# A reordered opening, an inner product in plain fp32 and a stencil by matrix products, in a four-stage kernel on one core

## The chip, the core and the metric

The kernel runs on one core of one Trainium2 chip. A core has TensorE (matrix products; the profile shows them as PE and the loading of their stationary operand as PEld), VectorE (DVE), ScalarE (ACT), GpSimd (POOL) and SyncE (SP), which here only issues transfers. ScalarE can issue transfers too (ACTq in the rows; SyncE's are SPq). The measure is the time of one execution on the device in microseconds; less is better.

## The reference, cut to what matters

The input x has 32 sequences of 128 tokens by 512 features, all in fp32. Four residual stages follow one another:

```
# 0: a score per token, a masked softmax over tokens, a mix of the tokens
attn_in = tanh(x @ W1a + b1a);  scores = attn_in @ v      # W1a is 512 x 128
p = softmax(where(mask, scores, -1e30));  x = x + (p @ x) / cnt
# 1: an adapter chosen by an index for each sequence, then a layer norm
z = relu(x @ Wd + bd);  y = x + z @ Wu + bu
x = x + (y - mean(y)) * rsqrt(var(y) + eps) * g + b
# 2: a stencil over the 128 x 512 plane of each sequence, with three numbers per sequence
x = x + zX * lap_x(x) + zY * lap_y(x) + zR * x * (1 - x)  # reflecting edges
# 3: a two-layer network, 512 -> 2048 -> 512; the last 128 output columns use an expert chosen by an index
x = x + concat(gelu(x @ W1 + b1) @ W2 + b2, gelu(x @ W1 + b1) @ We[i] + be[i])
```

## The kernel before, in words

Two sequences make a pair; there are 16 pairs (`NPAIR`). Work is written in steps p = 0 to 15. Step p runs the two-layer network of pair p on TensorE and, woven between its products, the front (stages 0 to 2) of pair s = p + 1. The hidden width is cut in 16 pieces t. Each t has `mlp_in` (12 products into `h_ps`), a gelu on ScalarE (`hidden`), a split of its result on ScalarE and VectorE, and `mlp_out` (6 products into the two banks `acc`), written one t later. A last `mlp_out` runs after step 15. The front of pair 0 stands alone, in a part called `opening` that every engine has.

Each engine runs its own list in the order in which it is written; semaphores join the lists (`wait_ge`, `then_inc`). There is no scheduler.

The accurate products are made from splits. A value is cut into a rounded part (type fp32r, `_hi`, made by a copy on ScalarE) and the rest (`_lo`, made by a subtraction on VectorE), and the product is the sum of three products of parts. The weights w1 and w2 with the experts are split once, in the opening and in step 0: `split_weights_hi(w)` on ScalarE makes two parts of piece w, `split_w1_lo(w)` and `split_w2_lo(w)` on VectorE the others. A piece needs the transfer of its group, `w_in[w // 2]`, and `_lo` lies in the memory of the raw weights. Elsewhere some products take plain fp32 operands. The inner product of stage 0 (`x @ W1a`, into `sc`, for both sequences of a pair) is plain for pairs 0 and 1. For pairs 2 to 15 it is made of 12 products of parts; for it ScalarE copies the whole of the turned input (`split_xT`, 128 x 1024) and VectorE subtracts (at the end of a step), and at t = 6 of step 0 both split W1a.

The opening's front of pair 0 goes: the inner product, tanh, the score product; penalties and tables made on VectorE from small inputs (`cols`, `pt_i`); maximum, exponentials, `soft`; the weights turned on TensorE and copied by ScalarE; `mix_projected` and `plain_pool`; `base`, `plain_up`, `moments`, `normalise` (it gives x2 in `xt`); `reaction` on ScalarE and `react` on VectorE. Then the stencil: the sum of the left and right neighbours is made by GpSimd (`neighbours`, into `ya`), the two edge columns by VectorE, `add_columns` adds zX times that, TensorE multiplies x2 by a matrix `lap` for the rows, and VectorE adds zY times that product. The result x3 is turned (`turn_x3`), split (`split_turned`), and then `mlp_in` of step 0 starts. Fillers (`keep_busy`) run small products on TensorE between these pieces.

SyncE issues nearly all loads: inputs of the opening, tables and adapters of the first three sequences (a number read from `idx` says which adapter; SyncE waits for `idx`, reads it and then issues), and the weights by groups 0 to 7. ScalarE issues a few small ones at its start.

## Time and profile before

| what | value |
|---|---|
| three runs of the kernel before | median 889.74 us (889.64 to 890.98) |
| the profiled execution: its own time | 891.44 us |
| its span, first to last instruction | 889.4 us |
| busy share: TensorE, VectorE, ScalarE, GpSimd | 98%, 71%, 52%, 12% |
| mean granted TensorE clock | 0.998 |
| chain that ended last | TensorE 93%, VectorE 4%, issue 1%, SyncE's queue 1% |

The span is the time between the first and the last instruction of the profiled execution. The own time of that execution is 2.0 us longer. The chain that ended last is followed back from the last instruction: where TensorE holds 93% of it, other engines matter only in the remaining stretches.

### The profile page before, as it was taken

The numbers are of one execution on the slowest core, as the hardware profiler recorded it, in microseconds if no ns is written. First come the engines' busy times: TensorE is split into PE (matmuls) and PEld (weight loads), VectorE is DVE, ScalarE is ACT, GpSimd is POOL, SyncE is SP. The second block draws the span as 40 slices with busy tenths as digits, with TensorE's granted clock in tenths as the row PEclk, the third lists the DMA queues.
The fourth block names the chain that finished last, engine by engine and source line by source line (L and its number), as shares of the span: only waits on it lengthen the run. The fifth ranks groups of instructions, "written<-read, shape, count | busy, mean of one in ns | idle before, by whom it ended". The sixth has DMA issues, their size and how long they took to land.

```text
span 889.4 us, 18877 instructions
## 1 busy us (share of the span) xinstructions
PE 871.8 (98%) x5574; PEld 786.8 (88%) x5574; DVE 627.7 (71%) x1322; ACT 465.9 (52%) x1000; POOL 105.6 (12%) x144
## 2 busy tenths in 40 slices
PE   7898999999999999999999999999999999999998
PEld 5777899999998999999999999998989999999897
DVE  4979768577686867768587786857767686776721
ACT  2476555556455454645555554464555555554432
POOL 1111100111110011100111110011110111110100
PEclk9999999999999999999999999999999999999999
DMA  8976355453635536354453734546354453633300
GB/s 247 346 210 193 100 152 152 122 153 112 187 109 140 161 114 187 100 165 142 123 143 117 195 106 137 153 123 178 102 169 136 124 154 111 199 107 102 107 1 24
DMA packets 150550, 126.74 MB, mean 143 GB/s; under 512 B 17336, under 2 KB 118328, under 8 KB 150524
## 3 DMA queue, kind: packets, MB, share of 16 engines
q1 hardware_dynamic: 150088, 126.35, 48.2%
q8 instruction: 12, 0.20, 0.1%
q10 hardware_dynamic: 436, 0.08, 0.1%
q14 instruction: 14, 0.11, 0.0%
HBM read 102.26 MB, written 8.39 MB: 124 GB/s over the span
## 4 chain that ended last, share of the span: by engine, by line
PE 93%; DVE 4%; issue 1%; SPq 1%; ACT 0%; DMA 0%; DVEq 0%; ACTq 0%
PE h_ps L956 40%; PE acc L973 39%; PE turn L988 3%; PE sc L1085 2%; PE wide L1005 1%; PE sc L999 1%; PE wide L1013 1%; PE turn L1013 1%; PE turn L1005 1%; PE wide L1017 1%; PE wide L1015 1%; PE turn L1015 1%; PE turn L1017 1%; PE sc L984 1%; DVE w2e_lo L710 0%
## 5 line engine op out<-in xcount | busy, mean ns | idle before, releaser
L506 ACT ACTIVATE h_hi<-h_ps,cols 128x256 fp32r<-128x256 f32 x192 | 91.4, 476 | 297.0 <-PE h_ps L956 297.0
L748 DVE TENSOR_TENSOR h_lo<-h_ps,h_hi 128x256 fp32r<-128x256 f32 x256 | 108.1, 422 | 179.4 <-ACT h_ps L508 177.2
L973 PE MATMUL acc<-w2e_hi,h_hi 128*128 128x512 f32 x512 | 214.1, 418 | 4.8 <-DVE h_lo L748 4.6
L973 PE MATMUL acc<-w2e_lo,h_hi 128*128 128x512 f32 x512 | 201.2, 393 | 0.0
L973 PE MATMUL acc<-w2e_hi,h_lo 128*128 128x512 f32 x512 | 200.4, 391 | 0.0
L956 PEld LDWEIGHTS h_ps<-x3T_hi,w_hi 128*128 128x128 f32 x1024 | 155.6, 189 | 20.1 <-issue 0.3
L956 PE MATMUL h_ps<-x3T_lo,w_hi 128*128 128x256 f32 x1024 | 164.4, 283 | 0.0
L956 PE MATMUL h_ps<-x3T_hi,w_lo 128*128 128x256 f32 x1024 | 164.3, 283 | 0.0
L956 PE MATMUL h_ps<-x3T_hi,w_hi 128*128 128x256 f32 x1024 | 163.1, 282 | 0.1
L508 ACT ACTIVATE h_ps<-h_ps,cols 128x256 f32<-128x256 f32 x256 | 114.7, 448 | 55.6 <-PE h_ps L956 49.2
L956 PEld LDWEIGHTS h_ps<-x3T_lo,w_hi 128*128 128x128 f32 x1024 | 141.0, 191 | 0.0
L956 PEld LDWEIGHTS h_ps<-x3T_hi,w_lo 128*128 128x128 f32 x1024 | 140.8, 191 | 0.0
L973 PEld LDWEIGHTS acc<-w2e_hi,h_lo 128*128 128x128 f32 x512 | 96.2, 188 | 22.1
L973 PEld LDWEIGHTS acc<-w2e_hi,h_hi 128*128 128x128 f32 x512 | 96.8, 189 | 19.9 <-issue 5.4
L715 DVE TENSOR_TENSOR w2e_lo<-w2e_raw,w2e_hi 128x512 fp32r<-128x512 f32 x120 | 106.2, 885 | 6.5 <-ACT w2e_hi L499 6.4
L973 PEld LDWEIGHTS acc<-w2e_lo,h_hi 128*128 128x128 f32 x512 | 97.0, 189 | 13.0 <-issue 0.5
L499 ACT CAST w2e_hi<-w2e_raw 128x512 fp32r<-128x512 f32 x120 | 74.5, 621 | 0.0
L460 POOL TENSOR_TENSOR res<-x,b_sb 128x384 f32<-128x384 f32 x32 | 33.0, 1030 | 317.3 <-DMA out_x<-res 302.9
L446 POOL TENSOR_TENSOR rstd<-vpe,half 128x1 f32<-128x1 f32 x32 | 18.4, 574 | 338.6 <-DVE vpe L807 338.6
L450 POOL TENSOR_TENSOR ya<-xt 128x510 f32<-128x510 f32 x32 | 33.2, 1036 | 84.3 <-DVE xt L817 84.3
L720 DVE TENSOR_TENSOR scratch<-xt,scratch 128x512 fp32r<-128x512 f32 x28 | 26.8, 959 | 20.4 <-ACT scratch L527 20.4
L746 DVE CAST h_hi<-h_ps 128x256 fp32r<-128x256 f32 x64 | 26.9, 420 | 13.1 <-ACT h_ps L508 13.1
(151 smaller groups left out, 1026.0 us busy)
## 6 DMA issues: line engine op xcount, KB each, us to landing
w2e_raw<-in_we SPq DMA_DIRECT2D x256, 128.0 KB, 2.3
scratch<-xt SPq DMA_DIRECT2D x60, 224.0 KB, 3.4
xt<-in_x SPq DMA_DIRECT2D x16, 512.0 KB, 3.6
out_x<-res SPq DMA_DIRECT2D x32, 256.0 KB, 2.1
dw_sb<-in_dw SPq DMA_DIRECT2D x31, 256.0 KB, 4.1
lnb_sb<-in_lnb SPq DMA_DIRECT2D x31, 256.0 KB, 4.2
uw_sb<-in_uw SPq DMA_DIRECT2D x31, 256.0 KB, 4.2
ub_sb<-in_ub SPq DMA_DIRECT2D x31, 256.0 KB, 3.8
```

Source lines behind the costliest of these rows:

```text
L450: pool.tensor_tensor(ya[:, j, 1:D - 1], xt[:, j, 0:D - 2], xt[:, j, 2:D], ALU.add).then_inc(nb_made, 1)
L460: pool.tensor_tensor(res[:, j, 0:SH], x3[:, j, 0:SH], b2_sb[:, :], ALU.add).then_inc(res_made, 1)
L499: act.copy(experts_of(w2e_hi, c), experts_of(w2e_raw, c)).then_inc(e_hi_made, 1)
L506: act.activation(h_hi[:, t % 2, :], h_slot(t), ACT.Gelu, bias=b1_sb[:, t:t + 1]).then_inc(hi_by_act, 1)
L508: act.activation(h_slot(t), h_slot(t), ACT.Gelu, bias=b1_sb[:, t:t + 1]).then_inc(gelu_made, 1)
L715: dve.tensor_tensor(experts_of(w2e_lo, c), experts_of(w2e_raw, c), experts_of(w2e_hi, c).bitcast(F32), ALU.subtract).then_inc(e_lo_made, 1)
L720: dve.tensor_tensor(wide_lo[j], source, wide_hi[j].bitcast(F32), ALU.subtract).then_inc(wide_lo_made[j], 1)
L746: dve.tensor_copy(h_hi[:, t % 2, :], h_slot(t)).then_inc(hi_by_dve, 1)
L748: dve.tensor_tensor(h_lo[:, t % 2, :], h_slot(t), h_hi[:, t % 2, :].bitcast(F32), ALU.subtract).then_inc(h_lo_made, 1)
L956: last = pe.matmul(h_slot(t), w[:, c, t * P:(t + 1) * P], v[:, c, :], start=(c == 0 and i == 0), stop=(c == DC - 1 and i == 2))
L973: last = pe.matmul(acc[j][:, :], v[:, t % 2, j * P:(j + 1) * P], w[:, t, cols], start=(t == 0 and i == 0), stop=(t == HC - 1 and i == 2))
L988: last = pe.matmul(dst, xT_v[:, c, j * P:(j + 1) * P], adapter(2 * s + j)[0][:, c, :], start=(c == 0), stop=(c == DC - 1))
```

## The change

Six things are changed.

- SyncE's opening no longer loads W1a; ScalarE's queue does, ahead of the two index rows. SyncE loads the turned input, then `pt_i` and `cols` (which ScalarE issued before). The input x and weight group 0 come later: x behind the two adapters, group 0 behind all tables of the first two sequences.
- ScalarE's opening splits weight pieces 0 and 1 after the bottleneck of stage 1, not before the copies; it makes two matrices, `rows_z` = zY times `lap` and `cols_z` = zX times the identity; and piece 4 is split in the opening instead of at t = 0 of step 0.
- The stencil of sequence 0 of pair 0 is made on TensorE: five products into `acc[0]` (one with `rows_z`, two of 511 columns and two of one column with `cols_z`). GpSimd's neighbour sum, the edge columns and one VectorE addition go for that sequence.
- VectorE's opening makes the `_lo` parts of piece 0 at its end, between and after the two `split_turned`.
- The inner product is plain fp32 for all pairs; the splits of the turned input and of W1a are gone.
- One filler of the opening has one product fewer.

```diff
...
             def opening():
                 for h in range(2):
                     half_c, half_rows = slice(h * DC // 2, (h + 1) * DC // 2), slice(h * D // 2, (h + 1) * D // 2)
-                    sp.dma_start(l0_w1_raw[:, half_c, :], l0_w1[half_rows, :].rearrange("(c p) n -> p c n", p=P)).then_inc(hid_in[h], 16)
                     sp.dma_start(xT_v[:, half_c, :], xT[half_rows, 0:TOK].rearrange("(c p) n -> p c n", p=P)).then_inc(hid_in[h], 16)
-                load_x(0)
+                sp.dma_start(pt_i, pt.rearrange("a n -> (a n)").partition_broadcast(P)).then_inc(pt_in, 16)
+                sp.dma_start(cols[:, :], cols_src).then_inc(cols_in, 16)
                 sp.wait_ge(idx_in, 32)
                 e = [index(0, 0)]
                 load_down(e[0], 0, 0)
                 e.append(index(0, 1))
                 load_down(e[1], 1, 1)
-                load_shared(0)
-                for j in range(2):
-                    load_down_bias(e[j], j, j)
-                es = [index(1, j) for j in range(2)]
-                for j in range(2):
-                    load_expert(0, j, es[j], w_in[0])
+                load_x(0)
                 load_norm_bias(e[0], 0, 0)
                 load_up(e[0], 0, 0)
+                for j in range(2):
+                    load_down_bias(e[j], j, j)
                 load_norm_bias(e[1], 1, 1)
                 load_up(e[1], 1, 1)
                 load_up_bias(e[0], 0, 0)
                 load_up_bias(e[1], 1, 1)
                 load_gain(e[0], 0, 0)
                 load_gain(e[1], 1, 1)
+                es = [index(1, j) for j in range(2)]
+                load_weights(0, es)
                 load_weights(1, es)
                 e.append(index(0, 2))
                 sp.wait_ge(u_done, 2)
@@ -473,7 +470,6 @@
             masks()
             root(0, 0)
             root(0, 1)
-            neighbours(0, 0)
             neighbours(0, 1)
             step(0, True)
             with nc.gpsimd.Fori(1, NPAIR - 1) as p:
...
+                for h in range(2):
+                    half_c, half_rows = slice(h * DC // 2, (h + 1) * DC // 2), slice(h * D // 2, (h + 1) * D // 2)
+                    act.dma_start(l0_w1_raw[:, half_c, :], l0_w1[half_rows, :].rearrange("(c p) n -> p c n", p=P)).then_inc(hid_in[h], 16)
                 act.dma_start(idx[:, 0, :], prof).then_inc(idx_in, 16)
                 act.dma_start(idx[:, 1, :], expert).then_inc(idx_in, 16)
-                act.dma_start(cols[:, :], cols_src).then_inc(cols_in, 16)
-                act.dma_start(pt_i, pt.rearrange("a n -> (a n)").partition_broadcast(P)).then_inc(pt_in, 16)
                 act.dma_start(zxyr[:, :, :].rearrange("p a n -> p (a n)"),
                               zXYR.rearrange("a n -> (a n)").partition_broadcast(P)).then_inc(z_in, 16)
 
@@ -591,13 +582,18 @@
                 act.wait_ge(cols_in, 16)
                 attention_in(0)
                 exponentials(0)
-                copy_u(0, 0, u_of[0])
+                for j in range(2):
+                    copy_u(0, j, u_of[j])
+                for j in range(2):
+                    copy_weights(0, j, at_of[j])
+                for j in range(2):
+                    plain_bottleneck(0, j, zT_of[j])
+
+                act.wait_ge(masks_made, LAP_OPS)
+                act.wait_ge(z_in, 16)
+                act.mul(rows_z[:, :], lap, zy[:, 0:1]).then_inc(stencil_made, 1)
+                act.mul(cols_z[:, :], ident[:, :], zx[:, 0:1]).then_inc(stencil_made, 1)
                 split_weights_hi(0)
-                copy_u(0, 1, u_of[1])
-                for j in range(2):
-                    copy_weights(0, j, at_of[j])
-                for j in range(2):
-                    plain_bottleneck(0, j, zT_of[j])
                 split_weights_hi(1)
                 act.wait_ge(tab, TAB_OPS)
                 reaction(0, 0)
@@ -606,15 +602,13 @@
                 split_turned(0, 0)
                 split_turned(0, 1)
                 split_weights_hi(3)
+                split_weights_hi(4)
 
             def step(p, front):
                 s = p + 1
-                more = front and not (isinstance(s, int) and s == NPAIR - 1)
                 first = isinstance(p, int) and p == 0
                 for t in range(HC):
                     hidden(p, t)
-                    if first and t == SPLIT_L0_AT:
-                        act.copy(l0_w1_hi[:, :, :], l0_w1_raw[:, :, :]).then_inc(l0_hi_made, 1)
                     if front and t == 0:
                         attention_in(s)
                     if front and t == 1:
@@ -635,18 +629,14 @@
                             split_up(s, j)
                         if t == STEADY["q"][j]:
                             reaction(s, j)
-                    if first and t + 4 < HC:
+                    if first and 0 < t and t + 4 < HC:
                         split_weights_hi(t + 4)
                     if experts_at(t, SPLIT_EXPERTS):
                         ahead, c = experts_at(t, SPLIT_EXPERTS)
                         if (ahead and front) or not (ahead or first):
                             split_experts_hi(p + ahead, c)
-                if front:
-                    split_turned(s, 0)
-                if more:
-                    split_xT(s + 1)
-                if front:
-                    split_turned(s, 1)
+                for j in range(2 if front else 0):
+                    split_turned(s, j)
 
             opening()
             step(0, True)
...
@@ -856,38 +847,40 @@
                 scores(0)
                 setup_stencil()
                 soft(0)
+                for j in range(2):
+                    base(0, j)
+                for j in range(2):
+                    moments(0, j)
+                for j in range(2):
+                    normalise(0, j)
+                react(0, 0)
+                dve.wait_ge(react_made, 1)
+                dve.wait_ge(lap_done, 1)
+                dve.tensor_tensor(x3[:, 0, :], acc[0][:, :], x3[:, 0, :], ALU.add).then_inc(x3_made, 1)
+                react(0, 1)
+                dve.wait_ge(react_made, 2)
+                dve.wait_ge(edge_made, 1)
+                dve.wait_ge(nb_made, 1)
+                dve.scalar_tensor_tensor(x3[:, 1, :], ya[:, 1, :], zx[:, 1:2], x3[:, 1, :],
+                                         ALU.mult, ALU.add).then_inc(v_made, 1)
+                dve.wait_ge(v_made, 1)
+                dve.wait_ge(lap_done, 2)
+                dve.scalar_tensor_tensor(x3[:, 1, :], acc[1][:, :], zy[:, 1:2], x3[:, 1, :],
+                                         ALU.mult, ALU.add).then_inc(x3_made, 1)
+                split_turned(0, 0)
                 split_w1_lo(0)
+                split_turned(0, 1)
                 split_w2_lo(0)
-                for j in range(2):
-                    base(0, j)
-                for j in range(2):
-                    moments(0, j)
-                for j in range(2):
-                    normalise(0, j)
-                for j in range(2):
-                    react(0, j)
-                    add_columns(0, j)
-                    dve.wait_ge(lap_done, j + 1)
-                    dve.scalar_tensor_tensor(x3[:, j, :], acc[j][:, :], zy[:, j:j + 1], x3[:, j, :],
-                                             ALU.mult, ALU.add).then_inc(x3_made, 1)
-                for j in range(2):
-                    split_turned(0, j)
                 for w in (1, 2):
                     split_w1_lo(w)
                     split_w2_lo(w)
 
             def step(p, front):
                 s = p + 1
-                more = front and not (isinstance(s, int) and s == NPAIR - 1)
                 first = isinstance(p, int) and p == 0
                 for t in range(HC):
                     if t == 0 and not first:
                         add_residual(p - 1)
-                    if first and t == SPLIT_L0_AT:
-                        dve.wait_ge(l0_hi_made, 1)
-                        dve.wait_ge(hid_done, 2)
-                        dve.tensor_tensor(l0_w1_lo[:, :, :], l0_w1_raw[:, :, :], l0_w1_hi[:, :, :].bitcast(F32),
-                                          ALU.subtract).then_inc(l0_lo_made, 1)
                     hidden(p, t)
                     if front and t == 0:
                         penalties(s)
...
@@ -1055,12 +1045,18 @@
                 for j in range(2):
                     pe.wait_ge(base_made, j + 1)
                     plain_up(0, j)
-                pe.wait_ge(masks_made, LAP_OPS)
-                for j in range(2):
-                    keep_busy(vrep[:, :], (14, 4)[j])
-                    pe.wait_ge(x2_made, j + 1)
-                    pe.wait_ge(z_made, 2)
-                    pe.matmul(acc[j][:, :], lap, xt[:, j, :], start=True, stop=True).then_inc(lap_done, 1)
+                keep_busy(vrep[:, :], 14)
+                pe.wait_ge(stencil_made, 2)
+                pe.wait_ge(x2_made, 1)
+                pe.wait_ge(z_made, 2)
+                pe.matmul(acc[0][:, :], rows_z[:, :], xt[:, 0, :], start=True, stop=True)
+                for to, source in ((slice(1, D), slice(0, D - 1)), (slice(0, D - 1), slice(1, D)),
+                                   (slice(0, 1), slice(1, 2)), (slice(D - 1, D), slice(D - 2, D - 1))):
+                    last = pe.matmul(acc[0][:, to], cols_z[:, :], xt[:, 0, source], start=False, stop=True,
+                                     skip_group_check=True)
+                last.then_inc(lap_done, 1)
+                pe.wait_ge(x2_made, 2)
+                pe.matmul(acc[1][:, :], lap, xt[:, 1, :], start=True, stop=True).then_inc(lap_done, 1)
                 for j in range(2):
                     keep_busy(vrep[:, :], (5, 3)[j])
                     turn_x3(0, j)
@@ -1072,18 +1068,10 @@
                     pe.wait_ge(th_made, s)
                     pe.wait_ge(z_made, 2 * s)
                     need(pe, side_lo_made[1], 2 * (s - SPLIT_FROM))
-                    if isinstance(p, int) and p == 0:
-                        pe.wait_ge(xT_in, 16)
-                        for c in range(DC):
-                            last = pe.matmul(sc[:, 0, :], l0_w1_raw[:, c, :], xT_v[:, c, :], start=(c == 0),
-                                             stop=(c == DC - 1))
-                    else:
-                        pe.wait_ge(xT_lo_made, p)
-                        pe.wait_ge(l0_lo_made, 1)
-                        for c in range(DC):
-                            for i, (w, v) in enumerate(((l0_w1_hi, xT_hi), (l0_w1_hi, xT_lo), (l0_w1_lo, xT_hi))):
-                                last = pe.matmul(sc[:, 0, :], w[:, c, :], v[:, c, :], start=(c == 0 and i == 0),
-                                                 stop=(c == DC - 1 and i == 2))
+                    pe.wait_ge(xT_in, 16 * s)
+                    for c in range(DC):
+                        last = pe.matmul(sc[:, 0, :], l0_w1_raw[:, c, :], xT_v[:, c, :], start=(c == 0),
+                                         stop=(c == DC - 1))
                     last.then_inc(hid_done, 1)
                 if t == 1:
                     score(s)
```

The list that SyncE runs first, before. `l_w_raw` is W1a, `xT_raw` the turned input, TENSOR_LOAD reads the index, `dw_sb` and `res` are the adapters of sequences 0 and 1, `xt` is x:

```order
L328 DMA l_w_raw<-in_l_w 128x2x128
L329 DMA xT_raw<-in_xT 128x2x256
L328 DMA l_w_raw<-in_l_w 128x2x128
L329 DMA xT_raw<-in_xT 128x2x256
L230 DMA xt<-in_x 128x2x512
L223 TENSOR_LOAD idx
L223 ISA x2
L246 ISA
L246 DMA dw_sb<-in_dw 128x4x128
```

The same place after:

```order
L326 DMA xT_raw<-in_xT 128x2x256 x2
L327 DMA b_sb<-in_pt 128x32
L328 DMA cols<-in_cols 128x18
L221 TENSOR_LOAD idx
L221 ISA x2
L244 ISA
L244 DMA dw_sb<-in_dw 128x4x128
L221 TENSOR_LOAD idx
L221 ISA x2
L244 ISA
L244 DMA res<-in_dw 128x4x128
L228 DMA xt<-in_x 128x2x512
```

W1a left this list, `pt_i` (`b_sb<-in_pt`) and `cols` came in, and x moved from ahead of the index to behind both adapters.

ScalarE's opening from the exponentials to the reaction, before. `w_hi` and `w2e_hi` are the rounded parts of a weight piece, `th` the copy of a projection (and later z), `prob` the softmax weights:

```order
L520 ACTIVATE prob,esum<-prob,nmax 128x128 x2
L533 COPY th<-turn 128x128
L488 CAST w_hi<-w_raw 128x4x128
L491 CAST w2e_hi<-w2e_raw 128x640
L533 COPY th<-h_ps 128x128
L538 COPY prob<-small 128x128
L538 COPY prob<-h_ps 128x128
L562 ACTIVATE th<-sc,db_sb 128x128
L562 ACTIVATE th<-acc,db_sb 128x128
L488 CAST w_hi<-w_raw 128x4x128
L491 CAST w2e_hi<-w2e_raw 128x640
L568 ACTIVATE x<-xt,qb,nzr 128x512 x2
```

And after, from the second copy of a projection:

```order
L529 COPY th<-h_ps 128x128
L534 COPY prob<-small 128x128
L534 COPY prob<-h_ps 128x128
L558 ACTIVATE th<-sc,db_sb 128x128
L558 ACTIVATE th<-acc,db_sb 128x128
L594 ACTIVATE rows_z<-b_sb,zxyr 128x128
L595 ACTIVATE cols_z<-ident,zxyr 128x128
L484 CAST w_hi<-w_raw 128x4x128
L487 CAST w2e_hi<-w2e_raw 128x640
L484 CAST w_hi<-w_raw 128x4x128
L487 CAST w2e_hi<-w2e_raw 128x640
L564 ACTIVATE x<-xt,qb,nzr 128x512 x2
```

The first two weight casts stood between the two copies into `th`; now all four stand behind z, with the two new matrices ahead of them, and directly ahead of the reaction.

VectorE's opening from the last pieces of the layer norm to the splits, before. `ya` holds the norm and later the neighbour sum, `xt` is x2, `x` is x3:

```order
L821 TENSOR_SCALAR ya<-xt 128x2
L812 SCALAR_TENSOR_TENSOR ya<-ya,mv,w2e_raw 128x512
L817 SCALAR_TENSOR_TENSOR xt<-ya,rstd,x 128x512
L821 TENSOR_SCALAR ya<-xt 128x2
L826 TENSOR_TENSOR x<-x,xt 128x512
L833 SCALAR_TENSOR_TENSOR x<-ya,zxyr,x 128x512
L871 SCALAR_TENSOR_TENSOR x<-acc,zxyr,x 128x512
L826 TENSOR_TENSOR x<-x,xt 128x512
L833 SCALAR_TENSOR_TENSOR x<-ya,zxyr,x 128x512
L871 SCALAR_TENSOR_TENSOR x<-acc,zxyr,x 128x512
L848 TENSOR_TENSOR x3T_lo<-turn,x3T_hi 128x4x128
L848 TENSOR_TENSOR x3T_lo<-wide,x3T_hi 128x4x128
```

The same place after:

```order
L802 SCALAR_TENSOR_TENSOR ya<-ya,mv,w2e_raw 128x512
L807 SCALAR_TENSOR_TENSOR xt<-ya,rstd,x 128x512
L812 TENSOR_SCALAR ya<-xt 128x2
L817 TENSOR_TENSOR x<-x,xt 128x512
L859 TENSOR_TENSOR x<-acc,x 128x512
L817 TENSOR_TENSOR x<-x,xt 128x512
L864 SCALAR_TENSOR_TENSOR x<-ya,zxyr,x 128x512
L868 SCALAR_TENSOR_TENSOR x<-acc,zxyr,x 128x512
L839 TENSOR_TENSOR x3T_lo<-turn,x3T_hi 128x4x128
L695 TENSOR_TENSOR w_lo<-w_raw,w_hi 128x4x128
L839 TENSOR_TENSOR x3T_lo<-wide,x3T_hi 128x4x128
L700 TENSOR_TENSOR w2e_lo<-w2e_raw,w2e_hi 128x640
```

One edge row and one addition of columns (L833) are gone for sequence 0; the addition from `acc` has no scale any more (L859); the first weight piece's subtractions (L695, L700) stand by the two splits of x3.

## Rows read from the trace of the kernel before

**Rows 1.** Busy time by stretch (us, busy and count per engine, granted clock, DMA share, GB/s)

```profile
17.00:18.00 1.00, 1.00 (x3) 0.48 (x3) 0.02 (x1) 0.37 (x1) 0.00 (x0) 0.50 1.05 393
36.10:96.10 60.00, 55.43 (x338) 48.21 (x339) 51.91 (x98) 40.44 (x79) 7.26 (x8) 1.00 0.70 209
255.60:308.80 53.20, 53.20 (x347) 48.46 (x346) 38.69 (x83) 28.65 (x62) 6.42 (x8) 1.00 0.49 142
```

**Rows 2.** The chain that ended last (start, us, what)

```profile
37.76 1.73 PE sc L1078 x8
...
97.51 1.64 PE sc L1085 x12
...
257.09 1.48 PE sc L1085 x12
```

**Rows 3.** Groups of instructions (busy, mean ns; idle time before)

```profile
L1085 PE MATMUL sc<-scratch,l_w_hi 128*128 128x256 f32 x112 | 21.3, 288 | 0.0
...
L929 DVE TENSOR_TENSOR scratch<-xT_raw,scratch 128x1024 fp32r<-128x1024 f32 x14 | 17.0, 1215 | 0.0
...
L491 ACT CAST w2e_hi<-w2e_raw 128x640 fp32r<-128x640 f32 x16 | 11.7, 729 | 0.0
```

**Rows 4.** The opening in order of time (start, us, engine and line; idle before)

```profile
4.27 0.39 SPq L246 DMA_DIRECT2D dw_sb<-in_dw  x1
...
11.29 0.42 DVE L769 TENSOR_TENSOR prob<-sc,prob 128x256 f32<-128x256 f32 x1 [1.54 <-PE sc L984]
...
14.08 0.30 PE L994 MATMUL small<-ident,prob 128*128 128x128 f32 x1 [1.10 <-DVE prob L783]
...
14.92 0.62 ACT L488 CAST w_hi<-w_raw 128x512 fp32r<-128x512 f32 x1 [1.69 <-DMA w2e_raw<-in_we]
...
15.94 0.39 SPq L265 DMA_DIRECT2D w2e_raw<-in_lng  x1
...
16.54 0.60 PE L999 MATMUL sc<-prob,th 128*128 128x128 f32 x2 [1.97 <-ACT prob L538]
...
16.94 1.92 PE L1022 MATMUL wide<-xt,prob 128*128 128x512 f32 x2
...
26.01 0.75 DVE L817 SCALAR_TENSOR_TENSOR xt<-ya,rstd,x 128x512 f32<-128x512 f32 x1
...
26.84 1.04 POOL L450 TENSOR_TENSOR ya<-xt 128x510 f32<-128x510 f32 x1 [0.46 <-DVE xt L817]
26.85 0.81 ACT L568 ACTIVATE x<-xt,qb,nzr 128x512 f32<-128x512 f32 x1 [6.04 <-DVE xt L817]
26.87 1.55 DVE L812 SCALAR_TENSOR_TENSOR ya<-ya,mv,w2e_raw 128x512 f32<-128x512 f32 x1
...
29.32 1.55 DVE L826 TENSOR_TENSOR x<-x,xt 128x512 f32<-128x512 f32 x1
...
33.87 0.75 DVE L871 SCALAR_TENSOR_TENSOR x<-acc,zxyr,x 128x512 f32<-128x512 f32 x1
...
36.10 0.71 PE L956 MATMUL h_ps<-x3T_hi,w_hi 128*128 128x256 f32 x4
```

**Rows 5.** Landing times of what SyncE issued at 15.8 us, 17.8 to 18.6, 25 to 26.3

```profile
w2e_raw<-in_lng SPq DMA_DIRECT2D x1, 256.0 KB, 6.5
...
w2e_raw<-in_we SPq DMA_DIRECT2D x2, 128.0 KB, 7.6
...
w2e_raw<-in_we SPq DMA_DIRECT2D x2, 128.0 KB, 6.2
```

**Rows 6.** Step 0, from its first gelu to the wait at t = 2

```profile
38.41 0.45 ACT L508 ACTIVATE h_ps<-h_ps,cols 128x256 f32<-128x256 f32 x1
...
39.27 0.42 DVE L746 CAST h_hi<-h_ps 128x256 fp32r<-128x256 f32 x1
...
44.53 0.40 ACT L520 ACTIVATE prob<-prob,nmax 128x128 f32<-128x128 f32 x1 [1.75 <-DVE nmax L773]
...
49.38 0.47 PE L973 MATMUL acc<-w2e_hi,h_hi 128*128 128x512 f32 x1 [1.51 <-DVE h_lo L748]
```

45 lines of the change are left out of this document (19 added, 26 removed).

## The prediction

> **What bounds the kernel now.** I read the shares of the page first, then the busy time by stretch, the chain of waits, and the timeline of the two places where TensorE isn't full. In a middle step TensorE is busy for the whole 53.2 us of the stretch, VectorE for 38.7 and ScalarE for 28.7 [rows 1]. There only TensorE's own work counts; what VectorE or ScalarE is spared is worth nothing. Two stretches are of another kind. Step 0 takes 60.0 us, of which TensorE is busy for 55.4 and VectorE for 51.9 [rows 1]: there the halves of the weights are made. And before 36.10 us, where the first product of the network starts [rows 4], a single chain runs through all engines. The change touches all three, and I price them apart.
>
> **The inner product, 14 times.** The 112 products of one kind, 8 to a pair, and the 14 subtractions of the turned input say that 14 pairs use the split form [rows 3]. In the chain a split inner product holds TensorE for 1.48 us and the plain one of pair 1 for 1.73 [rows 2], as 8 instructions instead of 12. Both stand at the same place of a step, behind `mlp_in(p, 0)`. The difference, 0.25 us, comes on a full TensorE: 14 x 0.25 = +3.5 us. What it spares, ScalarE's copy and a subtraction of 1.22 us on VectorE for each pair [rows 3], lies beside TensorE's work. One trace of it shows: in step 1 the split product took 1.64 us [rows 2], 0.16 above the others, as it had to wait for its operand. That wait goes: -0.15. The sum of this part is +3.35, with bounds of +2.8 (0.2 a pair) and +3.6. The split of W1a at t = 6 of step 0 goes too; TensorE isn't waiting there, its waits on VectorE come at other t, so I take nothing, at most -0.5.
>
> **The opening, path by VectorE.** I follow what sets x3 of sequence 1, which was complete at 33.87 + 0.75 = 34.62 us; `mlp_in` started 1.48 later [rows 4]. I call the first moment T. Against before:
> - The turned weights were ready on TensorE at about 14.4 (14.08 + 0.30), but ScalarE was at that time waiting for weight group 0 and then splitting it (cast from 14.92), and copied only behind it, so `mix_projected` started at 16.54 [rows 4]. Without the casts it starts about two small copies behind the turning, at 14.75: -1.8.
> - The two small products and two `plain_pool` then ran at half the clock: 0.50 was granted from 17 to 18 us, which is 1.2 GHz [rows 1], and the first `plain_pool` took 1.92 [rows 4]. Before it fell TensorE had had two idle waits, of 1.10 and 1.97 us [rows 4]. The second goes, so I take the full clock; the two pools then cost half: -1.9.
> - GpSimd's neighbour sum of sequence 0 ran 26.84 to 27.88, and the VectorE instruction beside it took 1.55 us; the same form on sequence 0 takes about 0.75, as the neighbouring L817 does [rows 4]. That sum is gone: -0.8. The one of sequence 1 stays.
> - One addition of columns (0.75, as L871) and an edge instruction go: -0.85 in all.
> - Ahead of all of it the score addition on VectorE starts at 11.29 [rows 4]. The turned input is now issued earlier, but `cols` and `pt_i` land behind it, and VectorE's tables behind them. I take 11.3 again, with bounds of 9.8 and 12.8.
>
> So by this path T = 34.62 - 5.35 = 29.3. The five new products need about 3.1 us at the full clock (three of 512 or 511 columns at half of 1.92 each, and two that are tiny); they start with x2 of sequence 0, at 26.76 before and about 23.1 now, and end near 26.1, when VectorE asks for them. They hide, just. ScalarE's two scalings hide in its wait for weights.
>
> **The opening, path by the weights.** This wait is new. ScalarE now does both casts of pieces 0 and 1 directly ahead of `reaction`, and they need group 0, which comes behind all tables. Before, the last table (`w2e_raw<-in_lng`) was issued at 15.94 and landed 6.5 us later [rows 4, 5], at 22.4. In the new order the same bytes have to be in when group 0 is complete: inputs, adapters, x, tables, group 0. The queue is idle for some 3 us while SyncE waits for the index, but before it ran thin too. I take 22.4, with bounds of 20.5 and 25.5; group 1 landed at about 18.0 + 7.6 = 25.6 [rows 5] and should again. From there: four casts, 2 x (0.62 + 0.73) = 2.7 less overlaps, 2.6 us; `reaction` 0.81; five VectorE instructions of 0.75 [rows 3, 4] (react, add, react, columns, rows): T = 22.4 + 2.6 + 0.8 + 3.7 = 29.5. The two paths end together; I take 29.5, and `mlp_in` 1.5 later, at 31.0 for 36.10: -5.1.
>
> **What step 0 gives back.** Behind T VectorE now has two subtractions of piece 0 more; one fills its wait for the split of x3, the other costs about 0.8. ScalarE has piece 4 to cast ahead of its first gelu (+1.35, the gelu began at 38.41 [rows 6], T + 3.8); and group 2 landed before at about 25.9 + 6.2 = 32.1 [rows 5], where ScalarE would now be ready for it at 32.0. So the first gelu ends near T + 5.6 or a little later, and VectorE's cast of it, before at 39.27 = T + 4.65 [rows 6], comes 1.0 to 1.2 later. VectorE's list is full from there to the maximum, the exponentials wait for it (ScalarE idle 1.75 ahead of 44.53), and the gelu behind them is what TensorE waits for at 49.38 [rows 6]. So this place moves with it one for one: +1.1, bounds +0.4 and +1.7. From there TensorE or VectorE is full and nothing is changed but the small things above.
>
> **Sum.** -5.1 + 1.1 + 3.35 = -0.65. The profiled execution has 891.44 us, 889.40 of span and 2.04 around it; it would become 890.8. It lies 1.70 above the median of the runs, 889.74, so on that scale I predict **889.1 us**. Less than 0.2%, 1.8 us, can't be told from no change.
>
> **Rivals.**
> - *The opening is better than I price it.* If group 0 lands at 20.5, or the tables start earlier, T is set by VectorE alone: with the scores at 10.3, T = 28.3. If then ScalarE's longer list costs step 0 only 0.4, the sum is -6.3 + 0.4 + 3.35 = -2.55: 887.2. For it: the turned input is issued 1 us sooner and x no longer stands behind it. Against: both paths must improve together. 0.29.
> - *The clock falls all the same.* TensorE still idles between its projections and the turning of the weights, 1.10 us before [rows 4] and more now, as the projections may come sooner. Then the pools cost 1.9 again, T = 31.2, and the sum is -3.4 + 1.1 + 3.35 = +1.05: 890.8. 0.12.
> - *Slower: the index words come late.* They were issued first on ScalarE's queue, and the adapter's load could go out at 4.27 [rows 4]. Now they stand behind W1a's 256 KB, next to 512 KB on the other queue. I have 2 us of delay in my idle 3 us. If group 0 is 3 us later, at 25.4, ScalarE waits, T = 32.5, and the sum is -2.1 + 1.1 + 3.35 = +2.35: 892.1. It decides from about 25 us for group 0. Against it: x and group 0 no longer stand ahead of what is needed. 0.11. By the Trainium skill, "DMA: Bandwidth & Descriptors", section "Queues, rings and completion order", a transfer engine takes turns between its queues, and a semaphore's increment comes only behind every earlier write of that engine on all queues; so the second queue gains the index nothing and its word would be counted as late as W1a and the turned input. No row here shows when the index landed.
> - *The plain product costs nothing.* If spared work elsewhere let TensorE run tighter, the 3.35 would go: 885.7. TensorE shows no wait in a middle step [rows 1]. 0.04.
>
> **How the numbers follow.** My forecast has 0.42; 0.02 is left over. My own case spreads from 887.6 to 890.6, so a tenth of it falls under the 0.2% mark. Faster: 0.29 + 0.04 + 0.04 = 0.37. Slower: 0.11 and a little of the clock case, 0.12. Same: 0.51. The range from 886.9 to 891.3 leaves out the late index, the free product and the tails.
>
> **What the changed profile would show.** The plain products at 1.73 us in every step and steps of 53.4; `mlp_in` first at 31.0; clock at full from 14 to 20 us; ScalarE's first weight cast near 22.4, ended by a landing, and `reaction` directly behind the fourth; the instruction beside x2 of sequence 1 at 0.75; TensorE's wait at t = 2 about 1.1 longer. I am wrong if the clock falls, if group 0 lands after 25, if the weights turn out far from the path, or if a middle step keeps its 53.15.

## The result and the profile after

| | before, same chip | changed |
|---|---|---|
| runs | 8 | 8 |
| median, us | 890.86 (889.64 to 892.44) | 893.00 (892.37 to 893.75) |
| profiled execution, own time | 891.44 | 893.21 |
| its span | 889.4 | 891.1 |
| mean granted TensorE clock | 0.998 | 0.998 |

The ratio is 1.0024, 95% interval 1.0013 to 1.0034: slower by 2.1 us, just past what can be told from no change. The forecast was 889.1, a gain of 0.65. The kernel before itself came out 1.1 us above the three runs that were shown, so the miss on the difference is 2.8 us, of 3.9 on the scale.

Line numbers from here on are those of the changed kernel: `mlp_in` is L946, `mlp_out` L963, the inner product L1073. The page, part 1 (busy time, share, instructions) and part 4 (shares of the chain that ended last):

```profile
PE 875.3 (98%) x5516; PEld 786.5 (88%) x5516; DVE 616.0 (69%) x1305; ACT 454.4 (51%) x987; POOL 103.8 (12%) x143
...
PE 91%; DVE 3%; SPq 2%; issue 1%; DMA 1%; ACT 1%; ACTq 0%; POOL 0%; DVEq 0%
```

TensorE's share of the chain fell by 2 points, and SyncE's queue and a transfer now stand in it with 3. The chain of waits at the inner products of steps 1 and 4 (start, us, what) answers to [rows 2]:

```profile
96.38 1.73 PE sc L1073 x8
...
256.45 1.73 PE sc L1073 x8
```

And the busy time of one middle step (stretch; length, busy time of PE, PEld, DVE, ACT and POOL; clock, DMA share, GB/s) answers to [rows 1]:

```profile
253.73:307.09 53.36, 53.36 (x342) 48.41 (x341) 37.99 (x81) 27.81 (x62) 6.42 (x8) 1.00 0.47 140
```

A step takes 53.36 us for 53.15, TensorE still full. The opening, in the timeline (start, us, engine, line, operation, and in brackets the idle time before it and who ended it), answers to [rows 4]:

```profile
6.37 0.40 SPq L244 DMA_DIRECT2D dw_sb<-in_dw  x1
...
13.99 1.02 PE L1012 MATMUL wide<-xt,prob 128*128 128x512 f32 x2
...
22.23 0.75 DVE L802 SCALAR_TENSOR_TENSOR ya<-ya,mv,w2e_raw 128x512 f32<-128x512 f32 x1
22.90 0.62 ACT L484 CAST w_hi<-w_raw 128x512 fp32r<-128x512 f32 x1 [6.68 <-DMA w2e_raw<-in_we]
...
26.04 0.69 DVE L817 TENSOR_TENSOR x<-x,xt 128x512 f32<-128x512 f32 x1 [2.06 <-ACT x L564]
...
28.88 0.75 DVE L868 SCALAR_TENSOR_TENSOR x<-acc,zxyr,x 128x512 f32<-128x512 f32 x1
...
31.11 0.71 PE L946 MATMUL h_ps<-x3T_hi,w_hi 128*128 128x256 f32 x4
```

The network starts at 31.11 us for 36.10. The line at 26.04 shows what held the opening at its end: VectorE waited 2.06 us for the reaction, which stands on ScalarE behind the four casts and so behind weight group 0. The opening gives 5.0 us, and yet the end is 1.7 later. Where it went shows in step 0. From ScalarE, VectorE, TensorE and GpSimd, in order of time, to be laid beside [rows 6]:

```profile
33.31 0.62 ACT L484 CAST w_hi<-w_raw 128x512 fp32r<-128x512 f32 x1 [1.21 <-DMA w2e_raw<-in_we]
...
34.58 1.28 ACT L504 ACT_TABLE_LOAD   x1
35.87 0.45 ACT L504 ACTIVATE h_ps<-h_ps,cols 128x256 f32<-128x256 f32 x1
...
36.35 0.42 DVE L736 CAST h_hi<-h_ps 128x256 fp32r<-128x256 f32 x1 [1.26 <-ACT h_ps L504]
...
46.10 1.00 POOL L457 TENSOR_TENSOR res<-x,b_sb 128x384 f32<-128x384 f32 x1 [21.21 <-DMA b_sb<-in_b]
46.24 0.88 DVE L767 TENSOR_TENSOR den<-esum,cnt 128x2 f32<-128x2 f32 x1
46.47 0.77 PE L963 MATMUL acc<-w2e_hi,h_hi 128*128 128x512 f32 x1 [2.32 <-DVE h_lo L738]
47.36 1.36 DVE L773 SCALAR_TENSOR_TENSOR prob<-prob,rden,ident 128x128 f32<-128x128 f32 x2
48.64 0.94 DVE L695 TENSOR_TENSOR w_lo<-w_raw,w_hi 128x512 fp32r<-128x512 f32 x1
...
51.26 0.47 PE L963 MATMUL acc<-w2e_hi,h_hi 128*128 128x512 f32 x1 [0.23 <-DVE h_lo L738]
```

The chain of waits over the same stretch begins with a transfer and reaches TensorE only at 51.26:

```profile
26.38 6.91 DMA w2e_raw<-in_we
...
34.58 1.28 ACT L504
35.87 0.46 ACT h_ps L504
...
51.26 1.63 PE acc L963 x6
52.89 1.44 PE h_ps L946 x12
```

I follow the lead over the kernel before from point to point, all in the timelines:

| point | before | changed | lead |
|---|---|---|---|
| first `mlp_in` | 36.10 | 31.11 | 4.99 |
| VectorE's cast of the first gelu | 39.27 | 36.35 | 2.92 |
| `mlp_out` of piece 2 | 49.38 | 46.47 | 2.91 |
| `mlp_out` of piece 3 | 52.42 | 51.26 | 1.16 |
| `mlp_out` of piece 4 | 57.20 | 56.05 | 1.15 |

From piece 4 on the lead stays (1.15 again at the last `mlp_out` of step 0), and 14 inner products then cost 14 x 0.21 = 2.9. 2.9 - 1.15 = +1.7, the difference of the spans. The loss of lead, 3.84 us, has two places: 2.07 between the start and the first gelu, and 1.75 between pieces 2 and 3.

The first place holds the cast of piece 4 (33.31 to 34.56) and a wait of 1.21 us ahead of it for the last transfer of weight group 2, issued at 26.38 and landed 6.9 us later. In the second place GpSimd adds the output bias, as soon as b2 has landed, beside VectorE: `den` took 0.88 us, the two instructions L773 1.36 and `w_lo` 0.94, in sum 1.74 more than in the kernel before (0.15, 0.61 and 0.68), which is the loss of this place. In the kernel before GpSimd did the same at 44.64, while VectorE had a wait of 1.70 behind it in which the delay vanished. That too is a load: b2 landed 1.5 us later than before, and VectorE came 3 us earlier. So there was a suspicion: the loads of step 0 keep their times, and an opening that ends earlier runs into them.

The Trainium skill, "SBUF — State Buffer", section "SBUF: two separate sides", says that VectorE and GpSimd share one pair of ports, which one instruction holds to its end when VectorE has two operands in SBUF. The trace agrees in kind: each of the three forms above has two such operands, and they are longer by 0.3 to 0.75 us there than in the kernel before.

### The profile page after: what moved, and what is told of

The parts are those of the page before. It is cut to its first block, busy times and chain, and to the rows that moved or that the text cites. A ratio compares the mean times of both kernels' runs of the same rounds, so it can differ in the third digit from the quotient of the medians.

```text
span 891.1 us, 18702 instructions
## 1 busy us (share of the span) xinstructions
PE 875.3 (98%) x5516; PEld 786.5 (88%) x5516; DVE 616.0 (69%) x1305; ACT 454.4 (51%) x987; POOL 103.8 (12%) x143
## 4 chain that ended last, share of the span: by engine, by line
PE 91%; DVE 3%; SPq 2%; issue 1%; DMA 1%; ACT 1%; ACTq 0%; POOL 0%; DVEq 0%
PE h_ps L946 39%; PE acc L963 38%; PE turn L978 3%; PE sc L1073 3%; DMA w2e_raw<-in_we 1%; PE sc L989 1%; PE wide L1003 1%; PE turn L1003 1%; PE turn L995 1%; PE wide L995 1%; PE wide L1007 1%; PE wide L1005 1%; PE turn L1005 1%; PE turn L1007 1%; PE sc L974 1%
## 5 line engine op out<-in xcount | busy, mean ns | idle before, releaser
L963 PE MATMUL acc<-w2e_hi,h_hi 128*128 128x512 f32 x512 | 214.0, 418 | 5.8 <-DVE h_lo L738 5.7
L963 PE MATMUL acc<-w2e_lo,h_hi 128*128 128x512 f32 x512 | 201.7, 394 | 0.0
L963 PE MATMUL acc<-w2e_hi,h_lo 128*128 128x512 f32 x512 | 200.8, 392 | 0.0
L946 PEld LDWEIGHTS h_ps<-x3T_hi,w_hi 128*128 128x128 f32 x1024 | 156.9, 189 | 20.9 <-DVE w_lo L695 0.3
L946 PE MATMUL h_ps<-x3T_hi,w_hi 128*128 128x256 f32 x1024 | 165.9, 284 | 0.1
L946 PE MATMUL h_ps<-x3T_lo,w_hi 128*128 128x256 f32 x1024 | 164.5, 283 | 0.0
L946 PE MATMUL h_ps<-x3T_hi,w_lo 128*128 128x256 f32 x1024 | 164.3, 283 | 0.0
L946 PEld LDWEIGHTS h_ps<-x3T_lo,w_hi 128*128 128x128 f32 x1024 | 141.1, 191 | 0.0
L946 PEld LDWEIGHTS h_ps<-x3T_hi,w_lo 128*128 128x128 f32 x1024 | 140.8, 191 | 0.0
L963 PEld LDWEIGHTS acc<-w2e_hi,h_lo 128*128 128x128 f32 x512 | 96.5, 188 | 22.2
L963 PEld LDWEIGHTS acc<-w2e_hi,h_hi 128*128 128x128 f32 x512 | 97.1, 190 | 21.4 <-issue 7.0
L963 PEld LDWEIGHTS acc<-w2e_lo,h_hi 128*128 128x128 f32 x512 | 97.3, 190 | 13.0 <-issue 0.5
L447 POOL TENSOR_TENSOR ya<-xt 128x510 f32<-128x510 f32 x31 | 32.1, 1037 | 84.8 <-DVE xt L807 84.8
```

Source lines behind the costliest of these rows:

```text
L447: pool.tensor_tensor(ya[:, j, 1:D - 1], xt[:, j, 0:D - 2], xt[:, j, 2:D], ALU.add).then_inc(nb_made, 1)
L946: last = pe.matmul(h_slot(t), w[:, c, t * P:(t + 1) * P], v[:, c, :], start=(c == 0 and i == 0), stop=(c == DC - 1 and i == 2))
L963: last = pe.matmul(acc[j][:, :], v[:, t % 2, j * P:(j + 1) * P], w[:, t, cols], start=(t == 0 and i == 0), stop=(t == HC - 1 and i == 2))
```

## The experiments

Each was timed beside the kernel before, whose median was 891.1 to 891.4 there, so ratios are compared, not times. The spans and moments are of one profiled execution each, and that isn't always a typical one: those of after_group2_first and after_split_inner were the slowest of 11, 2.9 and 2.4 us above their medians, those of after_fillers_t2 and after_residual_later the slowest too, by 1.0 and 0.5, while those of after_g2_dw_early, before_piece0_late and split_inner_p4_dw_g2 lay 1.2 to 1.5 below theirs. The expectations name suspects by letters: A is the plain inner product, D that step 0's loads keep their times; between them stand ScalarE's longer list, the clock and GpSimd's neighbourhood. "Start" is the first `mlp_in`, "piece t" the first product of `mlp_out` of that piece in the timeline.

| kernel | ratio (95%) | span | start | piece 2 | piece 3 | piece 4 | piece 6 |
|---|---|---|---|---|---|---|---|
| before | 1 | 889.4 | 36.1 | 49.4 | 52.4 | 57.2 | 64.6 |
| changed | 1.0024 (1.0013 to 1.0034) | 891.1 | 31.1 | 46.5 | 51.3 | 56.0 | 63.4 |
| plain_only | 1.0030 (1.0017 to 1.0042) | 892.1 | 35.0 | 48.3 | 52.3 | 57.1 | 64.5 |
| after_split_inner | 0.9991 (0.9982 to 1.0000) | 890.3 | 31.9 | 46.7 | 51.7 | 58.0 | 65.4 |
| after_piece4_back | 1.0019 (1.0010 to 1.0028) | 890.3 | 31.6 | 45.6 | 49.8 | 55.3 | 62.6 |
| split_inner_piece4_back | 0.9986 (0.9977 to 0.9995) | 887.3 | 31.3 | 45.3 | 49.7 | 55.1 | 62.5 |
| after_reaction_first | 1.0030 (1.0019 to 1.0042) | 891.5 | 30.1 | 46.6 | 51.7 | 56.5 | 63.9 |
| after_fillers_t2 | 1.0027 (1.0018 to 1.0036) | 892.3 | 31.2 | 46.4 | 50.5 | 57.2 | 64.5 |
| after_residual_later | 1.0022 (1.0013 to 1.0030) | 891.8 | 31.7 | 46.4 | 50.9 | 55.6 | 63.0 |
| before_piece0_late | 1.0002 (0.9992 to 1.0012) | 888.4 | 34.3 | 48.3 | 51.4 | 56.1 | 63.5 |
| after_group2_first | 1.0022 (1.0013 to 1.0031) | 893.8 | 30.8 | 44.8 | 47.9 | 57.0 | 66.2 |
| piece4_back_dw_early | 1.0007 (0.9996 to 1.0017) | 890.6 | 32.2 | 46.2 | 50.8 | 55.6 | 62.9 |
| after_g2_dw_early | 1.0003 (0.9992 to 1.0015) | 888.1 | 31.2 | 45.3 | 48.3 | 53.1 | 60.5 |
| split_inner_p4_dw_early | 0.9980 (0.9971 to 0.9989) | 888.1 | 31.3 | 45.3 | 50.2 | 55.0 | 62.4 |
| split_inner_p4_dw_g2 | 0.9978 (0.9968 to 0.9988) | 885.6 | 30.8 | 44.8 | 48.7 | 53.4 | 60.8 |
| split_inner_p4_dw_g2_residual | 0.9975 (0.9966 to 0.9984) | 886.6 | 31.7 | 45.7 | 48.7 | 53.5 | 60.9 |

### The two halves of the change apart

The kernel before with only its inner product made plain:

```diff
-                    if isinstance(p, int) and p == 0:
-                        ... plain product ...
-                    else:
-                        ... 12 products of parts ...
+                    pe.wait_ge(xT_in, 16 * s)
+                    ... plain product for every pair ...
```

> The kernel before with one thing of the change: the inner product of stage 0 in plain fp32 for all pairs, and its splits gone. Theory A (each of 14 products costs TensorE about 0.21 us more, in steps in which TensorE is full, and what the others are spared is worth nothing): steps of 53.36 us for 53.15, span 889.4 + 2.7 = 892.1, ratio 1.0030. Rival (the longer steps of the changed kernel come from something else in it, and this form is neutral): span 889.4, ratio 1.000.

Measured 1.0030, the span longer by 2.7. The product holds the chain for 1.73 us, as in the changed kernel. The inner product is by itself a loss of its full price. A side remark: its opening is that of the kernel before, and yet in this profile the network started 1.1 us sooner (35.0); at piece 4 (57.1 for 57.2) nothing of it was left. Step 0 gives back a chance lead as well as one that was made. It also says that the start of one kernel moves by some 1 us from one profile to another, and each lead below with it.

The other way round, the changed kernel with the split form given back (ScalarE's copy, VectorE's subtraction and the split of W1a at t = 6 with it; to make room, the two matrices `rows_z` and `cols_z` lie in the memory of `be_sb`, whose first load waits until they are used):

```diff
-                    ... plain product for every pair ...
+                    if isinstance(p, int) and p == 0:
+                        ... plain product ...
+                    else:
+                        ... 12 products of parts ...
```

> The changed kernel with the inner product back in the form of three products of parts (the two stencil matrices share memory with an expert bias that is loaded later, so SyncE waits for the first stencil product ahead of it). Theory A: steps of 53.15 again, span 891.1 - 2.8 = 888.3, ratio 0.9988; the first step keeps its shape, with the network's first product at 31.1 and TensorE's output of piece 2 at about 46.5. Rival (the opening's gain is lost for another reason, the freed engines are needed): about 890 or more.

Measured 0.9991, for 0.9988 expected. Without the plain product the opening is a gain, but one of 0.8 us (0.0009 x 891), where it starts the network 4.3 us earlier. Its profiled execution (890.3) doesn't show even that: from piece 3 to piece 4 it took 6.3 us for 4.8, at a granted clock of 0.61 from 52 to 56 us. The ratio over all runs is what holds here.

### ScalarE's order

Piece 4's cast back behind the gelus, first alone, then with the split inner product:

```diff
                 split_weights_hi(3)
-                split_weights_hi(4)
...
-                    if first and 0 < t and t + 4 < HC:
+                    if first and t + 4 < HC:
```

> The changed kernel with ScalarE's casts of weight piece 4 back at t = 0 of step 0. Theory A (the first gelus are late because these casts wait for group 2 ahead of them; TensorE idles, its clock falls, and that takes 1 to 2 us more): first gelu at about 33.4 for 35.9, no half clock from 46 to 50 us, output of piece 2 about 44.5, span 891.1 - 3.3 = 887.8 (887.3 to 889), ratio 0.998. Rival B (the loss comes from VectorE's two more subtractions behind x3): 0.3 us better, 890.8. Rival C (GpSimd's residual sums, which fall beside the softmax of pair 1, are the loss): the clock stays but VectorE's slow instructions stay too, about 889.5.

> Both edits on the changed kernel: inner product from parts, piece 4 at t = 0 of step 0. Theory A: the two add up, span 891.1 - 2.8 - 3.3 = 885.0, ratio 0.995, faster than both kernels. Rivals B and C: 888.0 and 886.7.

Measured 1.0019 and 0.9986: 0.0005 or some 0.4 us less each time, the same twice though each is within its interval. The 3.3 us that theory A expected didn't come. The cast and the wait for group 2 left the path ahead of the first gelu, piece 2 came 0.8 earlier and piece 3 1.5 earlier, and at piece 4 0.8 was left. What stopped it there is named by the chain of waits of split_inner_piece4_back:

```profile
48.56 5.62 DMA dw_sb<-in_dw
54.23 1.16 PE turn L1001 x8
```

TensorE was waiting for the fourth sequence's down weights, and in that chain, from 28 us on, nothing but SyncE's issues and readings of indices stands ahead of the load. This is the second load that keeps its time.

`reaction` ahead of the casts of pieces 0 and 1, which makes it independent of weight group 0:

```diff
-                split_weights_hi(0)
-                split_weights_hi(1)
                 act.wait_ge(tab, TAB_OPS)
                 reaction(0, 0)
                 reaction(0, 1)
+                split_weights_hi(0)
+                split_weights_hi(1)
```

> The changed kernel with ScalarE's two reactions ahead of the four casts of weight pieces 0 and 1. Theory A (in the changed kernel weight group 0, landing at 22.9 us, sets x3 through these casts): reaction at about 22.3 instead of 25.2, x3 of sequence 1 complete at 28.3 for 29.6, first product of the network at 29.8 for 31.1. Theory D (what the opening gains is given back in step 0, as the loads of step 0 keep their time and fall beside other work): of the 1.3 us at most 0.6 reach the end, span 890.5 to 891.1. Rival (step 0 only shifts): span 889.8.

Measured 1.0030, if anything slower. The network started at 30.08, 1.0 earlier, and all of that went into the wait for group 2, which grew from 1.21 to 2.48 (ScalarE's timeline):

```profile
33.49 0.63 ACT L484 CAST w_hi<-w_raw 128x512 fp32r<-128x512 f32 x1 [2.48 <-DMA w2e_raw<-in_we]
```

This is the cleanest picture of a moment that doesn't move: 33.31 before the edit, 33.49 after it.

In the kernel before, the casts of pieces 0 and 1 moved behind the bottleneck of stage 1, with piece 0's low parts, and nothing else of the change:

```diff
                 copy_u(0, 0, u_of[0])
-                split_weights_hi(0)
                 copy_u(0, 1, u_of[1])
...
                     plain_bottleneck(0, j, zT_of[j])
+                split_weights_hi(0)
                 split_weights_hi(1)
```

> The kernel before with one part of the change: weight piece 0 is split by ScalarE behind the bottleneck and by VectorE behind x3, all loads in their old order, so group 0 is there at 14.9 us. Theory: x3 of sequence 1 is complete 3.7 us earlier (1.8 for the wait, 1.9 for the clock), first product of the network at 32.4 for 36.1. If step 0 gives back 1.5 or more for VectorE's moved subtractions and the collisions of its loads, the span is 887.2 to 888.0; rival (the give-back comes from the new order of the loads only): 886.4.

Measured 1.0002: the start 1.8 us earlier in the profile, 1.1 of it left at the end of step 0 there, and nothing to tell in the medians. I had expected a start at 32.4, so this one doesn't show much.

### The clock and GpSimd

In the changed kernel TensorE waited 2.32 us ahead of piece 2, and its clock fell there; in the kernel before it waited 1.51 [rows 6] and kept it. Two stretches of the changed kernel, then the first of them in the one with fillers in that wait (stretch, busy times, clock):

```profile
46.00:48.00 2.00, 1.53 (x4) 1.27 (x5) 1.93 (x5) 2.00 (x5) 1.90 (x3) 0.53 1.07 344
48.00:50.00 2.00, 2.00 (x10) 1.71 (x9) 2.00 (x3) 0.24 (x1) 1.04 (x2) 0.61 1.05 356
...
46.00:48.00 2.00, 1.62 (x8) 1.39 (x9) 1.93 (x6) 2.00 (x5) 1.12 (x2) 1.00 0.89 241
```

```diff
                 if t == 1:
                     score(s)
+                if t == 3 and isinstance(p, int) and p == 0:
+                    keep_busy(vrep[:, :], 8)
```

> The changed kernel with eight small filler products on TensorE ahead of the output of hidden piece 2 in step 0, where it idles for 2.3 us. Theory A (TensorE fell to 1.2 GHz after its waits at 36 and 44 to 46 us, and the six products of piece 2 took 0.43 instead of 0.23 us each, 1.2 us in all): the clock stays at full from 46 to 50 us, span 891.1 - 1.0 = 890.1. Rival (VectorE's list, slowed beside GpSimd, sets the next wait anyway): no change, 891.1.

Measured 1.0027. The clock was full all along, and the time was no better. The slow products of piece 2 lie beside VectorE's work for piece 3, which sets the next wait with GpSimd beside it: TensorE now waited 0.97 us ahead of piece 3, for 0.23. So the full clock alone was worth little there. Piece 3 came 0.7 earlier, and that was lost at the down weights: TensorE waited 1.58 for them, as their load, issued at 48.54 in the changed kernel, went out at 50.38.

GpSimd's additions of the output bias held back until VectorE has made piece 4's low part:

```diff
                 if isinstance(p, int) and p == 0:
                     pool.wait_ge(b2_in, 16)
+                    pool.wait_ge(h_lo_made, 5)
```

> The changed kernel with GpSimd's residual sums of pair 0 held until the fifth hidden piece is split, about 5 us later, so that they don't run beside VectorE's softmax and weight pieces from 46 to 49 us. Theory C (these sums slow three VectorE instructions there by 2.1 us in all, and the output of piece 3 waits): VectorE's instructions there at their usual lengths, span 891.1 - 0.8 = 890.3, unless SyncE, which waits for the sums at t = 4, becomes late. Rival (the clock alone is the loss): 891.1.

Measured 1.0022, no difference. VectorE's instructions had their usual lengths again, 1.7 us less in all (not the 2.1 of the expectation), so piece 3's low part was ready at 49.34 for 51.11. But TensorE got to piece 3 at 50.85 only, and without a wait: its clock had fallen after the wait ahead of piece 2 (0.56 granted from 46 to 48 us), and now the slow products were the limit (VectorE's and TensorE's timeline, then the chain):

```profile
48.92 0.42 DVE L739 TENSOR_TENSOR h_lo<-h_ps,h_hi 128x256 fp32r<-128x256 f32 x1
...
50.85 0.48 PE L964 MATMUL acc<-w2e_hi,h_hi 128*128 128x512 f32 x1
...
46.44 2.90 PE acc L964 x6
49.34 1.65 PE h_ps L947 x12
```

So two limits lie side by side between pieces 2 and 3: 4.79 us by VectorE beside GpSimd, 4.4 by TensorE at the low clock. This experiment and the one with the fillers each took one away and met the other. With both gone, as in split_inner_p4_dw_g2_residual below, the stretch takes 3.05 us, for 3.04 in the kernel before. From start to piece 4 this kernel won 1.0; then TensorE waited 0.98 us ahead of piece 9, where it hadn't waited in the changed kernel:

```profile
73.88 0.47 PE L964 MATMUL acc<-w2e_hi,h_hi 128*128 128x512 f32 x1 [0.98 <-DVE h_lo L739]
```

VectorE's work is due there as well, so part of the delay is only moved.

### The loads themselves

Now the loads are moved, not what waits for them. Weight group 2 ahead of 768 KB that are needed later:

```diff
                 sp.wait_ge(u_done, 2)
+                load_weights(2, es)
                 load_down(e[2], 0, 2)
                 sp.wait_ge(z_made, 1)
                 load_down_bias(e[2], 0, 2)
                 load_xT(1)
-                load_weights(2, es)
```

> The changed kernel, with weight group 2's four transfers issued on SyncE ahead of the third sequence's down weights and the second pair's xT (768 KB) instead of behind them. In the changed kernel ScalarE's cast of piece 4 waits 1.21 us for group 2 (issued 26.38, landed 33.3) ahead of the table load and the first gelu (35.87), and from there an unbroken chain over ScalarE and VectorE runs to the output product of piece 3 (51.26). Theory L (three limits in a row: group 2's landing, then the elementwise chain, then the landing of the fourth sequence's down weights at about 54.2): the wait of 1.21 goes, the first gelu starts near 34.7, piece 2's output near 45.3, piece 3's near 50.1; but piece 4's output stays at 55.2 or later, because the down weights' transfer is behind the same bytes as before, so that the span gets 0.7 less (890.4), ratio to the kernel before 1.0017. Rival M (group 2's landing is the whole loss behind the table load): all 1.2 pass, span 889.9, ratio 1.0011. Rival N (the loss comes back in full elsewhere, as with reaction_first): span 891.1, ratio 1.0024.

Measured 1.0022 with a span of 893.8: as a time a failure, as a test the most telling. ScalarE's wait is gone and the first gelu starts at 34.24 for 35.87. Piece 3 comes at 47.9, for 51.3 in the changed kernel, since VectorE now does `den` ahead of GpSimd's start. That lead is gone at one instruction (timelines of ScalarE and TensorE, then the chain):

```profile
34.24 0.45 ACT L504 ACTIVATE h_ps<-h_ps,cols 128x256 f32<-128x256 f32 x1
...
55.29 2.07 PE L978 MATMUL turn<-dw_sb,xT_raw 128*128 128x128 f32 x8 [3.28 <-DMA dw_sb<-in_dw]
57.02 0.77 PE L963 MATMUL acc<-w2e_hi,h_hi 128*128 128x512 f32 x1
...
49.21 6.03 DMA dw_sb<-in_dw
```

TensorE waits 3.28 us for the fourth sequence's down weights, which were issued at 49.21 and needed 6.0 us. Then its clock is down (a mean of 0.77 granted from 52 to 56 us, 0.50 from 56 to 60), so that six products take 2.56 us for 1.39 and piece 6 comes at 66.2, 2.8 later than in the changed kernel. This profile is of the slowest of 11 executions, 2.9 us above the median, and 2.9 us is what the low clock costs in it; whether the others kept their clock no trace shows. The ratio of 1.0022 says that they too had nothing of the gain in the end. I had seen the third limit, at 54.2, but priced only its place and not the clock behind so long a wait; also I expected piece 3 at 50.1.

The down weights issued at hidden piece 1, ahead of weight group 6:

```diff
+                    if first and t == 1:
+                        load_front(LOADS["down"][0], s, 1, e1, 0)
-                    if front:
+                    if front and not (first and t == LOADS["down"][0]):
                         load_front(t, s, 1, e1, 0)
```

> The changed kernel with piece 4's ScalarE cast back behind the gelus (as in after_piece4_back, span 890.3), and with the fourth sequence's down weights issued in step 0 at hidden piece 1, ahead of weight group 6 and of the next pair's first expert pieces, near 44.7 us rather than at 48.60. Theory L: in after_piece4_back and in split_inner_piece4_back TensorE's products with these down weights wait 0.4 for their landing, and the chain of waits of the latter runs over SyncE's issues without a break from 28 us to that landing (48.56 + 5.62); the wait goes, piece 4's output comes at 54.9 instead of 55.3, span 889.9, ratio to the kernel before 1.0014. Rival: the next limit stands right behind it, and piece 4's output and the span stay (55.3, 890.3, 1.0019). If group 6 then lands too late, piece 4 or 6 is late by up to 0.8 and the ratio is 1.0025.

Measured 1.0007, better than the 1.0014 expected, while the profiled execution (890.6) shows nothing of it: it started late (32.2), and piece 3 was at 50.8 with GpSimd beside VectorE again. From start to piece 4 it took 23.4 for 23.6 in after_piece4_back. The medians and the one profile differ here by as much as the effect, so it says only that the move doesn't hurt.

Both moves in the changed kernel, and nothing else:

> The changed kernel with the two moves of SyncE's loads and nothing else: weight group 2 ahead of the third sequence's down weights and the second pair's xT, and the fourth sequence's down weights at hidden piece 1 of step 0. In after_group2_first piece 3's output came at 47.9 (51.3 in the changed kernel), and then TensorE waited 3.28 us for the fourth sequence's down weights (landed 55.2), fell to half its clock, and piece 4's output came at 57.0 and piece 5's at 61.8. Theory L (group 2's landing, then the elementwise chain, then the down weights' landing): the wait of 3.28 is gone, piece 4's output comes at 53.0 to 54.0 instead of 57.0, piece 5's near 57, and the start of the network (30.8, 5.3 ahead of before) is kept to within 1.5 to 2.0 us; with 2.9 us for the inner products the span is 888.8 (888.3 to 889.6), ratio to the kernel before 0.9998 (0.9990 to 1.0006). Rival (a later load of step 0 stands behind, as group 6 or the next pair's expert pieces, which the early down weights push back by 0.8 us): piece 4 or 6 waits on a DMA, span 890 to 891, ratio 1.0015.

Measured 1.0003, span 888.1, expected 0.9998 and 888.8. SyncE's issue and TensorE's products (timelines):

```profile
45.63 0.37 SPq L244 DMA_DIRECT2D dw_sb<-in_dw  x1
...
52.28 1.05 PE L980 MATMUL turn<-dw_sb,xT_raw 128*128 128x128 f32 x8
53.09 0.48 PE L965 MATMUL acc<-w2e_hi,h_hi 128*128 128x512 f32 x1
```

The load goes out 3 us sooner, TensorE has no wait at it, and piece 4 comes at 53.1: the start is 4.9 us earlier than in the kernel before, and at piece 6 4.1 are left, at the end of step 0 (piece 15's `mlp_out`, 90.4 for 94.5) still 4.1. The give-back is 0.8 for 3.9 us. By the ratios the two moves are worth 0.21%, 1.9 us, less than the 3.0 of the profiles; its runs spread from 890.0 to 894.1, and the profiled one (890.1) is among the best. A dependency of the other kind also appeared: the second pair's turned input, now behind group 2, was waited for 0.63 us.

### What beats both

The opening of the change, the split inner product, piece 4's cast behind the gelus and the early down weights, without SyncE's second reading of two indices:

```diff
-                es = [index(1, 2 * p + j) for j in range(2)]
+                es = es0 if first else [index(1, 2 * p + j) for j in range(2)]
```

> The opening of the changed kernel with the inner product of before (split in three), piece 4's cast back behind the gelus, the fourth sequence's down weights issued early as in piece4_back_dw_early, and SyncE's second reading of step 0's two expert numbers (1.1 us of its issue time) left out. split_inner_piece4_back had span 887.3 and ratio 0.9986. Theory L: 0.4 less for the wait that goes, and up to 0.4 more for the loads that come 1.1 earlier: piece 4's output at 54.5 to 54.8, span 886.7, ratio 0.9980. Rival (the next limit right behind): 887.3, ratio 0.9986.

The same with group 2 first:

> split_inner_p4_dw_early with weight group 2 also ahead of the third sequence's down weights and the second pair's xT. With piece 4's cast behind the gelus nothing in ScalarE's order waits for group 2 before about 33 us, so theory L expects no further gain: span within 0.3 of split_inner_p4_dw_early, ratio 0.9980. Rival (the bytes ahead of group 2 cost time on VectorE too, which makes the residuals of pieces 4 and 5): another 0.4 less, ratio 0.9976. If the xT of the second pair, used by step 0's inner product, is then late, TensorE shows a wait for xT near 33 us and the ratio is 0.999.

And with GpSimd's additions held back:

> split_inner_p4_dw_g2 (span 885.6, ratio 0.9978) with GpSimd's additions of the output bias held until VectorE has made the low part of hidden piece 4, so that they no longer run beside VectorE's work for pieces 3 and 4 (there one w2e_lo took 1.65 for 0.82, one w_lo 1.12 for 0.68). If that neighbourhood costs what it lengthens on VectorE, 0.8 to 1.0 us ahead of piece 3's output go: piece 3 at 47.7 for 48.7, span 884.9, ratio 0.9970. If it only moves onto the next pieces (as residual_later, 1.0022 for 1.0024, suggests): no difference, 885.6, ratio 0.9978.

Measured 0.9980, 0.9978 and 0.9975. By the ratio the last is 2.2 us faster than the kernel before (2.6 by the medians, 888.76 for 891.36) and about 4.4 faster than the change. The first two ratios are as expected, but they don't decide: 0.9980 (0.9971 to 0.9989) holds the rival's 0.9986 too, and 0.9978 lies between the two that were named. The profiles went otherwise: the first has a span of 888.1 for 886.7 and piece 4 at 55.0 for 54.5 to 54.8, as VectorE worked beside GpSimd again ahead of piece 3; the second has 885.6, 2.5 less than the first where 0.3 at most was expected, and is one of the two fastest of its 11. The third kernel was expected to gain 0.0008 if the neighbourhood cost its length; it showed 0.0003, which can't be told from none. In its profile piece 3 came 3.05 us behind piece 2 for 3.87, and TensorE waited 0.69 us ahead of piece 9, where it hadn't before.

## Why the prediction was wrong

Step by step, by its own parts.

- **Inner product: right in kind, a little too dear.** 1.73 us against 1.48, TensorE full, steps of 53.4, no wait in step 1: all as said. The price was 0.21 a pair for 0.25, 2.9 us in sum for 3.35. plain_only shows it alone: 2.7 in its span. Where the other 0.04 is, the rows don't say.
- **Opening by VectorE: right in its parts, too slow in its sum.** The clock stayed full, the pools took 1.02 for 1.92, and the instruction beside the missing neighbour sum 0.75 for 1.55. But this path didn't set T: VectorE stood idle for 2.06 us before its last five instructions, so by itself it would have come to about 27.6 for 29.3 (an estimate, 29.63 - 2.06). 1.1 of it is the score addition, at 10.22 for 11.3. The two paths didn't end together.
- **Opening by the weights: right.** ScalarE's first cast was ended by the landing of group 0 at 22.90 (22.4 forecast), T came from there, 29.63 for 29.5, and `mlp_in` started at 31.11 for 31.0. after_reaction_first, which took these casts off the path, started 1.0 sooner.
- **What step 0 gives back: wrong, 3.84 for 1.1.** This is the step that failed, in two terms. The first, up to VectorE's cast of the first gelu, was priced at 1.0 to 1.2 and measured 2.07. It took group 2's landing at 32.1 from the kernel before, though the same step had moved everything ahead of it on the queue: it came at 33.3. The second term was the sentence "from there TensorE or VectorE is full and nothing is changed but the small things above": 1.75 was lost between pieces 2 and 3, as b2 landed later and VectorE came earlier, so that GpSimd's additions fell on VectorE's path, with TensorE's low clock close behind as a second limit. And even if both had been right, the down weights' landing near 54.2 allowed piece 4 at about 55.1 and no earlier: a lead of 2.1, so a give-back of 2.9 (an estimate, with the landing of split_inner_piece4_back). after_g2_dw_early shows that the loads have a large part in it: with only two of them moved the give-back in the profile is 0.8.
- **The sum** was -0.65 and in the profile +1.7: +2.7 from step 0, +0.1 from the start, -0.5 from the inner product. None of the rivals was this one; the late index (892.1) came nearest in time and had the wrong place, as the adapter's load went out at 6.37, 2.1 us later than before, and group 0 landed at 22.9 all the same.
- **The range**, 886.9 to 891.3, missed 893.0 for two reasons: 1.1 us of it is the kernel before, which has a median of 890.9 to 891.4 over more runs and not 889.7, and the rest is step 0, whose upper bound I had put at 1.7.

That loads of step 0 take a large part of the gain is shown; that they take all of it isn't. In the profiles the two moves bring back 3.0 of 3.84 us, but the profile with both is one of the two fastest of its 11. By the ratios they bring back 1.9 us: plain_only has 1.0030 and the changed kernel 1.0024, so the opening is worth 0.5 us there, and 2.4 with the two loads moved (1.0003), of the 4.9 by which the network starts earlier. Where the other 2.5 us stay in an ordinary execution is open; some 1 us of it may be the start of the profiled kernel before, as plain_only's came 1.1 sooner with the same opening.

## What to carry to other kernels

When a stretch ahead of a loop gets shorter, list every transfer that the loop's first laps wait for, with its landing time, before any engine's gain is counted. Here the landings behind a full queue didn't move with the engines: the new start met them, and the slack that such a load had was the most that could be gained until the load itself was moved. And when one limit is taken away and nothing is gained, see what the engine waits for in its place, as with the two limits between pieces 2 and 3. And a product with fewer instructions isn't a cheaper one: on a full TensorE look at the time that each form holds it.

## What the runs showed of the hardware

- From issue to landing the two loads took 6.9 us (group 2's last, in the changed kernel) and 5.6 to 6.0 (the down weights, in two others), with 336 to 356 GB/s moving from 44 to 50 us, where the same kinds need 2.3 and 3.1 us in the median over the changed kernel. Some of SyncE's own issues were longer too: two of 128 KB took 1.97 us at 25.82, and 0.93 to 0.99 in most later places. But two at 43.56, with 312 GB/s moving, took 0.97 as well, so what makes them longer isn't shown. The Trainium skill, "DMA: Bandwidth & Descriptors", section "Queues, rings and completion order", says that each transfer engine takes the descriptors of a ring in their order. The trace agrees: in after_group2_first, where the 768 KB are issued behind group 2, ScalarE's wait of 1.21 us for it is gone.
- Beside GpSimd a VectorE instruction on 128 x 2 elements took 0.88 us for 0.15. It ended at 47.12, as GpSimd's addition did at 47.10: the delay of this tiny instruction was what was left of its neighbour, not its own length.
- TensorE's clock was down (0.53 granted from 46 to 48 us, the lower of its two levels, 1.2 GHz, for most of it) after a wait of 2.32 us in the changed kernel, and full (2.4 GHz) after one of 1.51 in the same place of the kernel before. The wait alone doesn't decide: one of 2.23 left the products of piece 2 at half the clock in split_inner_piece4_back and at the full one in split_inner_p4_dw_early. After 3.28 us it was at 0.50 from 56 to 60 us, with TensorE busy for all 4 of them. There the three groups of products behind the wait took 2.07, 2.56 and 1.96 us for 0.89, 1.39 and 1.43, together 2.9 more.
